# The last pass sums its second product by token rows; first weights on another queue

## What was changed

The first weights' load goes out on ScalarE's queue, and SyncE holds its later loads until the first quarter of x is in; the order of some products on TensorE and of some operations on VectorE in the first step is changed. In the last pass all four steps form the down product with tokens in the partitions, in 12 matmuls of 128x256 a block instead of 6 of 128x512, into the four output banks. x1 plus bias is formed by ScalarE, turned in 32x32 blocks by VectorE, written to DRAM in 16 transfers of 64 KB whose pieces are 128 bytes, and read back as rows. The output of the pass before the last (the first sequence) is turned by VectorE too and written straight to the output in 16 transfers of the same form. `turn_y` and `y_copy` are gone.

```diff
         held_up = nc.dram_tensor("held_up", [J, P, 4 * P], f32, kind="Internal").ap()
         held_dn = nc.dram_tensor("held_dn", [J, P, 2 * D], f32, kind="Internal").ap()
+        held_x1 = nc.dram_tensor("held_x1", [TB * T, D], f32, kind="Internal").ap()
         held_rows = nc.dram_tensor("held_rows", [P, NF * (D - SHARED)], f32, kind="Internal").ap()
         nat_x = mix[:, :, :, :].rearrange("p t k n -> p t (k n)").rearrange("p t (j d) -> p t j d", d=D)
...
         aux_ps = bank("aux_ps")
-        LAST_PS = [[(aux_ps, 0), (aux_ps, D), (up_ps[0], 0), (up_ps[0], D)],
-                   [(up_ps[1], 0), (up_ps[2], 0), (out_ps[0][0], 0), (out_ps[0][1], 0)]]
-        LAST_ROWS = [(0, 0, 2), (0, 2, 2), (1, 0, 1), (1, 1, 1), (1, 2, 1), (1, 3, 1)]
+        ROWS_PS = [[(out_ps[0][0], 0), (out_ps[0][0], D), (out_ps[0][1], 0), (out_ps[0][1], D)],
+                   [(out_ps[1][0], 0), (out_ps[1][0], D), (out_ps[1][1], 0), (aux_ps, 0)]]
+        LAST_ROWS = [(0, 0, 2), (0, 2, 2), (1, 0, 2), (1, 2, 1), (1, 3, 1)]
         x_loaded = [sem(f"x_loaded{t}") for t in range(2 * TB)]
         x_blocks = [sem(f"x_blocks{t}") for t in range(TB)]
...
                         .then_inc(x_loaded[2 * t + h], 16)
                 if t == 0:
-                    w0 = stage_up[:, 0, 0:4, :].rearrange("p s c -> p (s c)")
-                    sp.dma_start(w0.rearrange("p (k n) -> p k n", k=DK),
-                                 share_wi[0][:, 0:2 * P].rearrange("(k p) n -> p k n", p=P)).then_inc(up_loaded[0], 32)
+                    sp.wait_ge(x_loaded[0], 16)
             load_pair(1, share_wi[0], share_wo[0])
             load_pair_down(0, share_wi[0], share_wo[0])
             for j in range(2, J):
...
                 sp.dma_start(held[i, b, t], spill[:, DK * t:DK * (t + 1), :].rearrange("p k n -> p (k n)"))\
                     .then_inc(held_out[t], 16)
-            def store(n):
+            def store_blocks(n):
                 t, k = divmod(n, DK)
-                cols = slice(k * P, (k + 1) * P)
-                sp.wait_ge(y_rows, n + 1)
-                sp.dma_start(out_rows[:, 4 * t:4 * t + 4, cols], nat_y[:, t, :, cols]).then_inc(out_stored, 16)
+                dst = out[0, t * T:(t + 1) * T, :].rearrange("(j i) (k q c) -> i j k q c", i=Q, k=DK, q=NQ)
+                sp.wait_ge(y_back, n + 1)
+                for q in range(NQ):
+                    src = half(t, k)[q * Q:(q + 1) * Q, :].rearrange("i (j c) -> i j c", c=Q)
+                    sp.dma_start(dst[:, :, k, q, :], src).then_inc(out_stored, 16)
+            def turn_x1(n):
+                t, k = divmod(n, DK)
+                dst = held_x1[t * T:(t + 1) * T, :].rearrange("(j i) (k q c) -> i j k q c", i=Q, k=DK, q=NQ)
+                sp.wait_ge(x1_turned, n + 1)
+                for q in range(NQ):
+                    src = back[q * Q:(q + 1) * Q, n, :].rearrange("i (j c) -> i j c", c=Q)
+                    sp.dma_start(dst[:, :, k, q, :], src).then_inc(x1_out, 16)
+            def load_x1():
+                sp.wait_ge(x1_out, 16 * NQ * DK * TB)
+                sp.wait_ge(wu_ready, set_count(L1_SET, J - 1))
+                for t in range(TB):
+                    sp.dma_start(nat_y[:, TB + t, :, :],
+                                 held_x1[t * T:(t + 1) * T, :].rearrange("(j p) d -> p j d", p=P)).then_inc(x1_in, 16)
             def store_rows(i):
...
                     load_rows()
                 if j == J - 1 and PASSES[p][2] == "share":
                     hold(p, 0)
-                if it in (46, 47):
+                if it in (45, 46):
                     for n in range(2):
-                        store(2 * (it - 46) + n)
+                        turn_x1(2 * (it - 45) + n)
+                if it == 46:
+                    store_blocks(0)
+                    store_blocks(1)
+                    load_x1()
+                if it == 47:
+                    store_blocks(2)
+                    store_blocks(3)
             for i in range(len(LAST_ROWS) - 1):
                 store_rows(i)
-            sp.wait_ge(out_stored, 16 * (4 + len(LAST_ROWS)))
+            sp.wait_ge(out_stored, 16 * (4 * NQ + len(LAST_ROWS)))
         @block.gpsimd
...
                 product(up_ps[n][:, :], wu_hi[:, j, w, :], wu_lo[:, j, w, :], x_hi[:, b, op, :], x_lo[:, b, op, :],
                         start, stop).then_inc(up_done, 1)
+            def down_rows(s, blk, h):
+                j = s - J * (NP - 1)
+                c, t = BLOCK[blk]
+                f = 2 * j + c
+                if h == 0:
+                    if blk == "11":
+                        pe.wait_ge(rows_ready, j + 1)
+                    pe.wait_ge(hid_ready, made_count(s, blk))
+                    if j == 0 and blk in ("11", "22"):
+                        pe.wait_ge(out_taken[t], evacuated(t, NP - 2))
+                n = ring(s, blk)
+                for i in (2 * h, 2 * h + 1):
+                    ps, at = ROWS_PS[t][i]
+                    ps = ps[:, at:at + D]
+                    cols = slice(i * P, (i + 1) * P)
+                    pe.matmul(ps, hid_hi[:, n, cols], wd_hi[:, f, :], start=j == 0 and blk in ("11", "22") and at == 0,
+                              stop=False, skip_group_check=True)
+                    pe.matmul(ps, hid_hi[:, n, cols], wd_lo[:, f, :], start=False, stop=False, skip_group_check=True)
+                    mm = pe.matmul(ps, hid_lo[:, n, cols], wd_hi[:, f, :], start=False,
+                                   stop=j == J - 1 and blk in ("21", "12"), skip_group_check=True)
+                    if j == J - 1 and blk in ("21", "12"):
+                        mm.then_inc(rows_done, 1)
+                if j < J - 1 and h:
+                    mm.then_inc(down_done, 1)
             def down(s, blk, k):
-                if s < 0:
+                p, j = divmod(s, J)
+                if p == NP - 1:
+                    down_rows(s, blk, k)
                     return
-                p, j = divmod(s, J)
                 m = PASSES[p][0]
                 c, t = BLOCK[blk]
                 f = 2 * j + c
...
                     if blk == "11":
                         if p == FIRST_PASS[m]:
                             pe.wait_ge(wd_ready, dn_count(m, j))
-                        if p == ROWS_PASS:
-                            pe.wait_ge(rows_ready, j + 1)
                     pe.wait_ge(hid_ready, made_count(s, blk))
                     if j == 0 and p and blk in ("11", "22"):
                         pe.wait_ge(out_taken[t], evacuated(t, p - 1))
...
                 cols = slice(k * P, (k + 1) * P)
                 n = ring(s, blk)
                 start = j == 0 and blk in ("11", "22")
-                stop = j == J - (2 if p == NP - 1 else 1) and blk in ("21", "12")
+                stop = j == J - 1 and blk in ("21", "12")
                 mm = product(out_ps[t][k][:, :], wd_hi[:, f, cols], wd_lo[:, f, cols], hid_hi[:, n, :],
                              hid_lo[:, n, :], start, stop)
                 if k == DK - 1:
...
                 up(1, "P6")
                 down(0, "22", 0)
                 up(1, "P2")
+                up(1, "P7")
                 down(0, "22", 1)
-                up(1, "P7")
+                up(1, "P5")
                 down(0, "12", 0)
-                up(1, "P5")
+                up(1, "P4")
                 down(0, "12", 1)
-                up(1, "P4")
                 up(1, "P3")
             def last_operands(it):
...
                 up(it + 1, "P3")
                 down(it, "12", 1)
-            def turn_y(b, n):
...
-            def down_rows(blk):
...
-            def last_step():
...
             def gate_first(b):
                 pe.wait_ge(gate_sums[b], GATE_TERMS)
                 if b:
...
                 if it == X_STEP[3] - 1:
                     last_operands(it)
                     continue
-                if it == NS - 1:
-                    last_step()
-                    continue
                 up(it + 1, "P1")
                 if it == 40:
                     gate_second(1)
...
                 if it == 28:
                     gate_first(0)
                 down(it, "21", 1)
-                if it == 45:
-                    turn_y(0, 0)
-                if it == 46:
-                    turn_y(0, 2)
                 up(it + 1, "P5")
                 down(it, "22", 0)
                 up(it + 1, "P4")
...
                     gate_second(0)
                 down(it, "22", 1)
                 up(it + 1, "P3")
-                if it == 45:
-                    turn_y(0, 1)
-                if it == 46:
-                    turn_y(0, 3)
                 down(it, "12", 0)
                 if it == 39:
                     gate_first(1)
...
                                             scale=pair_w[:, b, 0:1])
                 op.then_inc(out_taken[t], 1)
-            def y_copy(b, n):
+            def bias_x1(n):
                 t, k = divmod(n, DK)
-                if b == 0 and n == 0:
```

(77 more changed lines are left out.)

## The program it belongs to

```python
x = x + _L0_cond_ref(x, type_idx, ...)   # relu experts and shared MLPs, mixed by a softmax gate
x = x + _L1_cond_ref(x, part_idx, ...)
...
# in _L1_cond_ref, 1024 hidden features:
h = gelu(einsum('bnd,hd->bnh', x, fc1_w) + fc1_b)
shared = einsum('bnh,sh->bns', h, fc2_w) + fc2_b             # 192 columns, the same for both sequences
expert_x = einsum('bnh,bph->bnp', h, experts_w[indices]) + experts_b[indices][:, None, :]   # 64 columns
return concatenate([shared, expert_x], axis=-1)
```

## The kernel as it stood

| what | value |
|---|---|
| time, median of 3 (lowest to highest) | 515.68 us (514.26 to 516.0) |
| the profiled execution: its time, its span | 516.47 us, 514.7 us |
| TensorE matmul busy | 506.3 us, 98% |
| TensorE weight load busy | 417.6 us, 81% |
| VectorE busy | 348.5 us, 68% |
| ScalarE busy | 254.1 us, 49% |
| GpSimd busy | 210.4 us, 41% |
| mean granted TensorE clock | 0.997 |

### Its profile

The page is one execution under the profiler, slowest core; times in us unless marked ns, Lnnn a source line. Parts: engine busy times, 40 slices in busy tenths (PEclk is TensorE's granted clock), DMA queues, the critical chain, the costliest instruction groups (busy, mean ns, idle before and its releaser), DMA issues.

```text
span 514.7 us, 6908 instructions
## 1 busy us (share of the span) xinstructions
PE 506.3 (98%) x2265; PEld 417.6 (81%) x2265; DVE 348.5 (68%) x546; ACT 254.1 (49%) x435; POOL 210.4 (41%) x235
## 2 busy tenths in 40 slices
PE   7999999999999999999999999999999999999997
PEld 6777888888888888888888888888888888787887
DVE  1989676565666666665576565767766668897656
ACT  3746433532343544454433343455465558985464
POOL 2778123331005535643552003375775763652000
PEclk8999999999999999999999999999999999999999
DMA  8746201142232443333111012417341350000013
GB/s 254 154 141 189 83 21 42 41 116 68 68 98 73 101 133 75 105 85 99 50 60 44 0 81 92 135 42 246 103 143 43 102 184 1 1 1 0 1 41 124
DMA packets 62664, 44.26 MB, mean 86 GB/s; under 512 B 33700, under 2 KB 54180, under 8 KB 62628
## 3 DMA queue, kind: packets, MB, share of 16 engines
q1 hardware_dynamic: 62484, 43.68, 28.6%
q10 hardware_dynamic: 144, 0.13, 0.1%
HBM read 30.95 MB, written 12.85 MB: 85 GB/s over the span
## 4 chain that ended last, share of the span: by engine, by line
PE 86%; DVE 3%; ACT 2%; issue 1%; POOL 0%; DVEq 0%; ACTq 0%
PE out_ps L661 15%; PE out_ps L662 15%; PE out_ps L663 15%; PE up_ps L661 13%; PE up_ps L662 13%; PE up_ps L663 13%; DVE hid_lo L1230 1%; DVE up_ps L1219 1%; ACT up_ps L953 1%; PE aux_ps L811 0%; ACT hid_hi L962 0%; PE out_ps L811 0%; DVE stage_up L1259 0%; DVE u L1219 0%; DVE mix L1244 0%
## 5 line engine op out<-in xcount | busy, mean ns | idle before, releaser
L960 ACT ACTIVATE hid_hi<-up_ps 128x512 fp32r<-128x512 f32 x159 | 95.6, 601 | 131.8 <-DVE up_ps L1219 100.2
L551 POOL TENSOR_TENSOR wu_lo<-stage_up,wu_hi 128x896 fp32r<-128x896 f32 x32 | 68.4, 2138 | 198.6 <-ACT wu_hi L970 198.6
L661 PE MATMUL out_ps<-hid_hi,wd_hi 128*128 128x512 f32 x376 | 147.0, 391 | 0.1
L663 PE MATMUL out_ps<-hid_hi,wd_lo 128*128 128x512 f32 x376 | 146.4, 389 | 0.0
L662 PE MATMUL out_ps<-hid_lo,wd_hi 128*128 128x512 f32 x376 | 146.3, 389 | 0.0
L1219 DVE TENSOR_TENSOR up_ps<-up_ps,u 128x512 f32<-128x512 f32 x141 | 98.4, 698 | 55.2 <-PE up_ps L663 51.6
L661 PE MATMUL up_ps<-x_hi,wu_hi 128*128 128x512 f32 x329 | 129.0, 392 | 2.4 <-POOL x_lo L587 1.1
L663 PE MATMUL up_ps<-x_hi,wu_lo 128*128 128x512 f32 x329 | 128.1, 389 | 0.0
L662 PE MATMUL up_ps<-x_lo,wu_hi 128*128 128x512 f32 x329 | 128.0, 389 | 0.0
L1227 DVE SCALAR_TENSOR_TENSOR hid_lo<-up_ps,hid_hi 128x512 fp32r<-128x512 f32 x159 | 108.5, 683 | 23.9 <-ACT hid_hi L960 23.9
L661 PEld LDWEIGHTS out_ps<-hid_hi,wd_hi 128*128 128x128 f32 x376 | 70.6, 188 | 15.0 <-POOL wd_lo L557 0.5
(11 more groups left out here) (150 smaller groups left out, 365.7 us busy)
## 6 DMA issues: line engine op xcount, KB each, us to landing
held_share<-spill SPq DMA_DIRECT2D x12, 512.0 KB, 2.8
stage_up<-in_L_cond_expert_wi_dram SPq DMA_DIRECT2D x32, 128.0 KB, 2.7
stage_dn<-in_L_cond_expert_wo_dram SPq DMA_DIRECT2D x16, 256.0 KB, 3.1
stage_dn<-in_L_cond_share_wo_dram SPq DMA_DIRECT2D x12, 256.0 KB, 4.5
back<-held_share SPq DMA_DIRECT2D x12, 256.0 KB, 3.8
stage_up<-in_L_cond_share_wi_dram SPq DMA_DIRECT2D x22, 128.0 KB, 4.2
spill<-held_share SPq DMA_DIRECT2D x6, 256.0 KB, 3.5
out_dram<-stage_up SPq DMA_DIRECT2D x6, 256.0 KB, 2.3
```

What stands on the lines that cost most here:

```text
L551: pool.tensor_tensor(wu_lo[:, j, :, :], stage_up[:, j, 1:8, :], wu_hi[:, j, :, :].bitcast(f32), ALU.subtract).then_inc(wu_ready, 1)
L661: pe.matmul(ps, hi_w, hi_m, start=start, stop=False, skip_group_check=True)
L663: return pe.matmul(ps, lo_w, hi_m, start=False, stop=stop, skip_group_check=True)
L960: act.activation(dst, src, ACT.Relu).then_inc(hi_done, 1)
```

## A guess before measuring

TensorE, busy for 98% of the span, was taken to bound the kernel. Last pass 3.1, first weights' load 0.9 and first step's order 0.6 sum to 4.6 us: 515.7 - 4.6 = 511.1, say 511.0 us, range 509.0 to 513.6.

## Timing with the edit

The kernel now needs 0.93% less time.

The kernel takes 510.75 us (median of 4, 510.46 to 511.07) where the kernel before takes 515.84 us beside it: a ratio of 0.9907 (95% interval 0.9884 to 0.9929), 5.1 us less. The profiled executions have spans of 514.7 us before and 509.1 us after, 5.6 us apart.

A forecast was written before the change was run, and what follows sets the result against it.

The forecast's parts named there:

- the start: Start of the kernel: 0.9 us from the first weights' earlier load plus 0.6 us from the first step's new order.
- the last pass: End of the kernel: transposes taken off TensorE, less the cost of finer matmuls, give 3.1 us.
- the order of the first step: First step: the new order should ease TensorE's 0.8 us wait for hid_lo, counted as 0.6 us.
- the second half of x: Start: it comes later because later loads are held back, so the load's gain is counted as only 0.9 us.
- What makes the load early: Start: first weights on their own queue, with later loads held back, should land about a microsecond sooner.
- The turns removed: Last pass: eight turns of four transposes each leave TensorE, 8 x 0.44 = 3.5 us, a little more.
- The finer matmuls: Last pass: 256-column matmuls in three more steps, twelve blocks, nearly even with 512-column ones; 0.5 us allowed.
- The tail: Behind the last matmul: one small add and one store, taken to stay as before.
- The new transposes on VectorE: Steps 45 and 46: two ahead of a sum, claimed to fit in VectorE's idle time.
- The way to a slower kernel: x1's DRAM writes: at half the read rate, x1 back near 520 us, kernel end near 524 us; slower overall 0.07.

## Afterwards

### Why the total came out right and two of its terms did not

The forecast was 511.0 us and 510.75 us were measured, but two terms were missed in opposite directions and nearly cancelled: the start was counted as 1.5 us and brought 2.8, the last pass was counted as 3.1 us and brought 2.2. That the total lies within 0.3 us is luck; the view behind it, that TensorE bounds the kernel (98% busy) and that time taken off it at either end comes off the kernel, held.

The gain has two main causes. The last pass gives about 2.2 us: with the change at the start undone the kernel took 513.59 us against 515.80 us, because 3.75 us of turns on TensorE are gone and finer matmuls and a longer tail take 1.6 us of it back. The load of the first weights, kept clear of the others, gives about 2.3 us: with it alone the kernel took 513.49 us against 515.80 us, because TensorE waits less for the weights and does not fall to half its clock behind the wait. Another 0.5 us is put down to the order of the first step (the wait for `hid_lo`, the low part of the hidden layer, stays at 0.8 us with the load alone and is 0.3 us in the full change). That is 5.0 us of the measured 5.1, and the start has 2.8 of it.

**The start, counted as 0.9 us for the load: too small, and this is the term that missed most.** It took the wait of 2.0 us for the first weights as the only price of their coming late, put the clock at nothing, and took something off for the second half of x, for which TensorE does not wait in the full change. The wait did shrink, from 2.0 to 0.6 us. But behind it the granted clock before was 0.56 from 8 to 10 us and 0.59 from 10 to 12 us, at the 1.2 GHz level for most of it, though TensorE was busy the whole time; after, it was 1.00 throughout. With the weights as late as before and TensorE kept busy on zeros while it waited, the first down product (the first use of the second weights) came at 14.46 us instead of 16.06 us: 1.6 us was the clock alone, in the profiled execution. The Trainium skill's page "TensorE: Matmul & The Clock Gate", section "What's actually happening", says that the throttled rate is the default and that activity releases it. The traces agree in that the clock fell behind the idle time of 2.0 us and came back while TensorE worked, and did not fall behind 0.6 us; but it stood at 1.00 in the first microsecond of the kernel, in which TensorE was idle. The loss does not occur in each execution of the kernel before, because the arrival of the weights varies (6.16 us in one trace, 6.97 us in another with the same start). The executions of the kernel before that kept the full clock (mean granted clock 0.999 or 1.000) took 514.60 us in the median, those that did not 516.27 us. With the zeros in the wait, which keep the clock but leave the weights late, the median is 514.77 us, and with the load alone 513.49 us. So of the 2.3 us the clock is about 1.0 us, which had been counted as nothing, and the earlier arrival itself about 1.3 us, which had been counted as 0.9 us.

**What makes the load early** was put as "sent on their own queue, with later loads held back". Only the second half of that works. With the weights left on SyncE's queue and the hold alone the kernel took 513.55 us, the same as with both (513.49 us). On ScalarE's queue without the hold the kernel took 517.78 us, 2.0 us more than before, and the weights came at 7.19 us instead of 5.57 us with the hold, although both were issued at 1.79 us. The hold keeps the later loads from sharing the transfers while the weights are under way; that this sharing is how they delay them is argued from these three runs. The Trainium skill's page "DMA: Bandwidth & Descriptors", section "Queues, rings and completion order", has each DMA engine take turns between the queues it has work for. By that alone one would expect a load with a queue to itself to come sooner than the same load third in a shared one, and the traces, 7.19 us against 6.16 and 6.97 us, do not show it.

**The order of the first step, counted as 0.6 us,** brought 0.5 us by the wait that it was meant to shorten. It was not run alone. In the full change TensorE also waits 0.5 us for the low part of the first down weights, a wait that the kernel with the load alone does not have, and its first down product comes at 13.39 us instead of 13.11 us.

**The turns removed, 3.5 us or a little more,** were right. The chain of the kernel before has 3.75 us for the eight, and they are gone.

**The finer matmuls, allowed 0.5 us: too small by half.** They cost 1.1 us. A step of the last pass takes 10.57 us instead of 10.21 us, in its first step too, where no transfer of the change runs yet, so it is the form of the matmuls and not the traffic. The forecast read 0.70 us for three matmuls of 512 columns and 0.35 us for three of 256 off one place, beside narrow ones; in a step of wide ones alone three take 0.68 us. In the last pass of the new kernel a group of three wide ones and a group of six narrow ones each take 0.70 us or a little more, and a step has seven of the first and eight of the second: 15 groups at 0.02 to 0.025 us more make the 0.36 us, about half of it on the wide matmuls, which were not changed. The Trainium skill's page "TensorE: Matmul & The Clock Gate", section "Back-to-back issue gap", gives 2.5 ns of fixed cost a matmul at full clock as an isolated figure; an estimate by it for the 24 additional matmuls would be 0.06 us a step, and the measured 0.36 us decides.

**The tail, taken as unchanged,** grew from 3.2 to 3.7 us, counted from the start of the last matmul, as the last add now waits behind a wider one and the last store took 2.7 instead of 2.4 us. With the turns at 3.75 us by the chain's pieces, 1.1 us for the matmuls and 0.5 us for the tail the last pass comes to about 2.2 us, as measured alone, where 3.1 us had been counted.

**The new transposes on VectorE** were to fit in its idle time, and did: TensorE's waits for VectorE in the last passes are 0.2 us before and after.

**The way to a slower kernel, writes in 128-byte pieces at half the rate of reads,** did not come. Sixteen were issued in 8.49 us, where sixteen reads had taken 11.27 us, and landed 1.9 us after their issue; x1 was back at about 501 us, 3 us sooner than forecast, and the first add began at about 502 us, when its matmuls were done.

### What to carry to other kernels

Where TensorE waits at the start of a kernel, read the granted clock of the few microseconds behind the wait: an engine that is busy for the whole of them may be working at half speed, and closing the wait then gives back more than the wait. If the operand cannot come sooner, filler matmuls through the wait give back the clock's part (here 1.0 us in the medians). In this kernel the load came early by keeping other loads back while it was under way, not by another queue. When wide matmuls are cut in two, compare a whole step of each form, not two neighbours: the wide ones that stay can become slower too.

### What the runs showed of the hardware that was not expected

- Half clock behind an idle time of 2.0 us (and of 2.3 us), none behind 1.5, 1.2 and 0.6 us, all within the first 8 us of a kernel. The first matmuls behind the 2.0 us still ran at a granted clock of 1.00; the half clock then lasted from about 8.2 to 11.6 us, with TensorE busy.
- The same program falls in two groups of times about 2 us apart: 513.4 to 514.8 and 515.6 to 517.0 us before, 511.6 to 512.2 and 513.6 to 514.2 us with the last pass alone. With the hold alone the times lay within 513.3 to 513.7 us. The groups are nearly those of the granted clock: of the 28 executions before, the 13 with a mean of 0.996 or 0.997 are all at 515.8 us or above, and only 3 of the 15 with 0.999 or 1.000 are above 515.2 us. What makes the weights arrive at one time or another is open.
- A load on an otherwise empty queue came later (7.19 us) than the same load third on the shared one (6.16 and 6.97 us).
- Beside matmuls of 256 columns those of 512 columns stood 0.233 us apart instead of 0.227 us, at a granted clock of 1.00. The kernel before has the same behind a turn (0.233 us from 487.69 to 488.62 us). Why is open.
